# Keys and values of the context by seven block products instead of eight

### Which function is being tuned?

```python
q = jnp.einsum('bsd,hde->bhse', q_in, Wq)
k = jnp.einsum('btd,hde->bhte', k_in, Wk)     # k_in = context, 8 x 1601 x 512
v = jnp.einsum('btd,hde->bhte', v_in, Wv) + bv[None, :, None, :]
scores = jnp.einsum('bhse,bhte->bhst', q, k) * scale
p = jax.nn.softmax(scores, axis=-1)
o = jnp.einsum('bhst,bhte->bhse', p, v)
```

### What does the change do?

Each of the two projections of a half context (768 or 833 tokens) is cut into two by two blocks in tokens, in input features and in output features, and made by Winograd's form of Strassen's algorithm: seven block products in place of eight. GpSimd makes the sums of the context blocks (four per half) and, once, of the weight blocks. A job is now one product for 128 output features of keys (6 matmuls of 384 or 450 columns), or for two or one token tiles of values (12 or 6 matmuls of 256 columns); the 65 tokens that do not fill the blocks have jobs of their own ("rest"). Products that share a sum stay in the same PSUM bank and add up there: after each job the bank is copied out by ScalarE, or added to what was stored by VectorE, and the next job of that bank goes on accumulating. The jobs of one bank and the other alternate. A half context's keys come first, then its values, and the rounds of a batch take the first half for all four groups of heads, then the second. The context comes in four blocks per half from arrays laid out on the host as contiguous rows. The loads of the first feed-forward weights now wait for the last projection job. The core of the diff, new functions and the job plan:

```diff
+    SEGMENTS = range(7)
+    P2, P1, P6, P7, P4, P5, P3 = SEGMENTS
+    ADDED = (P1, P5, P3)
+    WITH_REST = (P2, P1, P5, P3)
+    QUADRANT = {P2: (0, 0), P1: (0, 0), P6: (0, 1), P7: (1, 1), P4: (1, 0), P5: (1, 1), P3: (0, 1)}
+    OPENS = (P2, P1, P5)
...
+    def job_us(job):
+        s, kind, u, m = job
+        if kind == "k":
+            return 1.2 if s % 2 and m in WITH_REST else 1.04
+        return {"a": 1.44, "b": 0.72, "rest": 2.1 if m else 0.7}[u]
+
+    def paired(s, kind):
+
+        units = (0, 1) if kind == "k" else ("a", "b")
+        return [(s, kind, u, m) for m in SEGMENTS for u in units]
+
+    def spread(jobs, slots):
+
+        total, done = sum(job_us(x) for x in jobs), 0.0
+        for job in jobs:
+            n, q = slots[min(len(slots) - 1, int((done + job_us(job) / 2) * len(slots) / total))]
+            PLAN[n + 1][q].append(len(JOBS))
+            JOBS.append(job)
+            SLOT.append((n, q))
+            done += job_us(job)
+
+    FIRST_JOBS = [(0, "k", u, m) for m in SEGMENTS for u in (0, 1)]
+    JOBS.extend(FIRST_JOBS)
+    SLOT.extend((-2, 0) for _ in FIRST_JOBS)
+    EARLY = range(6)
...
+    rests = [[(s, "v", "rest", m) for m in (0, 1)] if s % 2 else [] for s in range(NS)]
+    spread(paired(0, "v") + paired(1, "k") + rests[1] + paired(1, "v"), all_slots(range(-1, 3)))
+    for s_ in range(2, NS):
+        last_ = s_ == NS - 1
+        spread(paired(s_, "k") + rests[s_] + paired(s_, "v"), all_slots(range(4 * s_ - 5, 4 * s_ - 1)) + ([(NR - 5, q) for q in range(4)] + [(NR - 4, 0)] if last_ else []))
+    NJ = len(JOBS)
...
+    def job_bank(k):
+        return int(JOBS[k][2] in (1, "b", "rest"))
+
+    def job_owner(k):
+        s, kind, u, m = JOBS[k]
+        return "v" if (m == 1 if u == "rest" else m in ADDED) else "a"
...
+    def sp_context(sp, s):
+        for i, j, half in ((P2, 0, 1), (P1, 0, 0), (P7, 1, 0), (P4, 1, 1)):
+            sp.dma_start(x_f[s % 2][i][:, :, :].rearrange("p c t -> p (c t)"), quarter(s, j, half))\
+                .then_inc(sem(f"ctx_loaded{s % 2}"), 16)
...
+        for s in range(2, NS):
+            sp.wait_ge(sem("job_done"), ALL_OF[s - 2] + 1)
+            sp_context(sp, s)
...
+    def act_cast(act, s, i):
+
+        w = width_of(s, i)
+        act.wait_ge(sem("sums_ready"), s + 1)
+        if s == 0:
             act.wait_ge(sem("self_proj_done"), 2 * NC + NT)
-        if x >= 2:
-            act.wait_ge(sem("job_done"), LAST_JOB[x - 2] + 1)
-        act.copy(x_h[x % 2][:, :, 0:w], raw[x % 3][:, :, 0:w]).then_inc(sem("ctx_high"), 1)
-
-    def pool_split(pool, x):
-
-        w = GROUPS[LOADS[x][1]][1]
-        pool.wait_ge(sem("ctx_high"), x + 1)
-        for c in range(NC):
-            pool.tensor_tensor(x_l[x % 3][:, c, 0:w], raw[x % 3][:, c, 0:w], x_h[x % 2][:, c, 0:w].bitcast(F32), ALU.subtract)\
-                .then_inc(sem("ctx_low"), 1)
+        else:
+            act.wait_ge(sem("job_done"), LAST_USE[s - 1][i] + 1)
+        act.copy(x_h[i][:, :, 0:w], x_f[s % 2][i][:, :, 0:w]).then_inc(sem("ctx_high"), 1)
...
+    def pool_sums(pool, link, s):
+
+        f = [x[:, :, 0:W0] for x in x_f[s % 2]]
+        pool.wait_ge(sem(f"ctx_loaded{s % 2}"), 64 * (s // 2 + 1))
+        link(pool.tensor_tensor(f[P5], f[P7], f[P4], ALU.add))
+        link(pool.tensor_tensor(f[P7], f[P1], f[P7], ALU.subtract))
+        link(pool.tensor_tensor(f[P6], f[P5], f[P1], ALU.subtract))
+        if s % 2:
+            for dst, src in ((P5, P1), (P3, P2)):
+                link(pool.tensor_copy(x_f[1][dst][:, :, W0:WIDE], x_f[1][src][:, :, W0:WIDE]))
+        pool.tensor_tensor(f[P3], f[P2], f[P6], ALU.subtract).then_inc(sem("sums_ready"), 1)
+        pool.wait_ge(sem("sums_ready"), s + 1)
+
+    def pool_low(pool, s, i):
+        w = width_of(s, i)
+        pool.wait_ge(sem("ctx_high"), 7 * s + i + 1)
+        pool.tensor_tensor(x_l[s % 2][i][:, :, 0:w], x_f[s % 2][i][:, :, 0:w], x_h[i][:, :, 0:w].bitcast(F32), ALU.subtract)\
+            .then_inc(sem("ctx_low"), 1)
...
+    def pool_weight_sums(pool, link, m):
+
+        f = wb_f[m]
+        pool.wait_ge(sem(f"kv2_loaded{m}"), 64)
+        link(pool.tensor_tensor(f[:, P5], f[:, P7], f[:, P1], ALU.subtract))
+        link(pool.tensor_tensor(f[:, P7], f[:, P3], f[:, P7], ALU.subtract))
+        link(pool.tensor_tensor(f[:, P6], f[:, P3], f[:, P5], ALU.subtract))
+        pool.tensor_tensor(f[:, P4], f[:, P2], f[:, P6], ALU.subtract).then_inc(sem("weight_sums"), 1)
+        pool.wait_ge(sem("weight_sums"), m + 1)
+
+    def high_weights(act, m):
+
+        act.wait_ge(sem("weight_sums"), m + 1)
+        act.copy(wb_h[m][:, :, :, :], wb_f[m][:, :, :, :]).then_inc(sem("split_high"), 1)
+
+    def low_weights(eng, m):
+
+        eng.wait_ge(sem("split_high"), m + 1)
+        eng.tensor_tensor(wb_l[m][:, :, :, :], wb_f[m][:, :, :, :], wb_h[m][:, :, :, :].bitcast(F32), ALU.subtract)\
+            .then_inc(sem("split_low"), 1)
...
+    def pe_bank_copied(pe, k):
+
+        before = BEFORE[k]
+        if before is not None:
+            o = job_owner(before)
+            pe.wait_ge(sem(f"job_copied_{o}"), COUNTS[o][before])
+
+    def three_products(pe, out, i, s, stationary, moving, opens):
+
+        for c in (0, 1):
+            for n, (u, w) in enumerate((("h", "h"), ("h", "l"), ("l", "h"))):
+                m = pe.matmul(out, stationary(u, c), moving(w, c), start=opens and c == 0 and n == 0, stop=c == 1 and n == 2,
+                              skip_group_check=True)
+        return m
...
     def pe_project(pe, k):
 
-        job = JOBS[k]
-        x = job[1]
-        t0, w = GROUPS[LOADS[x][1]]
-        if k >= 2:
-            pe.wait_ge(sem("job_copied_v" if k % 2 else "job_copied_a"), k // 2)
-        pe.wait_ge(sem("ctx_low"), NC * (x + 1))
-        if job[0] == "k":
-            e = job[3] * P
-            for c in range(NC):
-                for n, (wt, xt) in enumerate(((wk_h, x_h[x % 2]), (wk_h, x_l[x % 3]), (wk_l, x_h[x % 2]))):
-                    m = pe.matmul(ring[k % 2][:, 0:w], wt[:, c, e:e + P], xt[:, c, 0:w],
-                                  start=c == 0 and n == 0, stop=c == NC - 1 and n == 2)
+        s, kind, u, m = JOBS[k]
+        out = ring[job_bank(k)]
+        pe_bank_copied(pe, k)
+        pe.wait_ge(sem("ctx_low"), 7 * s + max(operands_of(JOBS[k])) + 1)
+        if kind == "v":
+            pe.wait_ge(sem("split_low"), 2)
+
+        def x_part(i):
+            return {"h": x_h[i], "l": x_l[s % 2][i]}
+
+        def w_part(mat, i):
+            return {"h": wb_h[mat][:, i], "l": wb_l[mat][:, i]}
+
+        if kind == "k":
+            w, x, wt = width_of(s, m), x_part(m), w_part(0, m)
+            last = three_products(pe, out[:, 0:w], m, s, lambda q, c: wt[q][:, c, u * P:(u + 1) * P],
+                                  lambda q, c: x[q][:, c, 0:w], m in OPENS)
+        elif u == "rest":
+            rows = W1 - W0
+            parts = ((P1, 0, True),) if m == 0 else ((P2, 0, False), (P5, G, True), (P3, G, False))
+            for i, col, opens in parts:
+                x, wt = x_part(i), w_part(1, i)
+                last = three_products(pe, out[0:rows, col:col + G], i, s, lambda q, c: x[q][:, c, W0:W1],
+                                      lambda q, c: wt[q][:, c, :], opens)
         else:
-            i, half = job[3], job[4]
-            r, j, t = VTILES[i]
-            cols = slice(0, D) if half is None else slice(half * G, half * G + G)
-            t1 = BASES[r][j] + TILES[r][t][0] - t0
-            rows = tile_width(i)
-            for c in range(NC):
-                for n, (xt, wt) in enumerate(((x_h[x % 2], wv_h), (x_h[x % 2], wv_l), (x_l[x % 3], wv_h))):
-                    m = pe.matmul(ring[k % 2][0:rows, 0:cols.stop - cols.start], xt[:, c, t1:t1 + rows], wt[:, c, cols],
-                                  start=c == 0 and n == 0, stop=c == NC - 1 and n == 2)
-        m.then_inc(sem("job_done"), 1)
+            x, wt = x_part(m), w_part(1, m)
+            for t in ((0, 1) if u == "a" else (2,)):
+                col = (t % 2) * G
+                last = three_products(pe, out[:, col:col + G], m, s, lambda q, c: x[q][:, c, t * P:(t + 1) * P],
+                                      lambda q, c: wt[q][:, c, :], m in OPENS and t != 1)
+        last.then_inc(sem("job_done"), 1)
...
+    def job_evacuated(eng, copy, k):
+
+        s, kind, u, m = JOBS[k]
+        owner = job_owner(k)
+        eng.wait_ge(sem("job_done"), k + 1)
+        if u == "rest":
+            rows, t = slice(0, W1 - W0), value_tile(1, 0, 3)
+            upper, lower, bank_ = v[1][rows, t, G:2 * G], v[1][rows, t, 0:G], ring[job_bank(k)]
+            if m == 0:
+                copy(upper, bank_[rows, 0:G]).then_inc(sem("job_copied_a"), 1)
+                return
+            eng.wait_ge(sem("job_copied_a"), COUNTS["a"][written_before(k)])
+            copy(lower, bank_[rows, 0:G])
+            eng.tensor_tensor(upper, bank_[rows, G:2 * G], upper, ALU.add).then_inc(sem("job_copied_v"), 1)
```

(238 more changed lines are left out.)

345 lines of the change are left out of this document (156 added, 189 removed).

### What did one profiled run look like?

The page is one execution under the profiler, slowest core; times in us unless marked ns, Lnnn a source line. Parts: engine busy times, 40 slices in busy tenths (PEclk is TensorE's granted clock), DMA queues, the critical chain, the costliest instruction groups (busy, mean ns, idle before and its releaser), DMA issues.

```text
span 1507.9 us, 30335 instructions
## 1 busy us (share of the span) xinstructions
PE 1447.8 (96%) x13008; PEld 1075.4 (71%) x13008; DVE 753.4 (50%) x1293; ACT 567.6 (38%) x1184; POOL 253.9 (17%) x290
## 2 busy tenths in 40 slices
PE   8799899999999999999999998998989999999998
PEld 7579788887888887878888776786478754444444
DVE  6732332443544545445446457446976544444444
ACT  3323333343434343434344454452433133333332
POOL 1323222211111121111111230502061000000000
PEclk9899999999999999999999999999999999999999
DMA  7013111010101010101011136206000158888881
GB/s 265 2 47 101 44 47 43 22 47 22 47 23 42 26 43 22 47 22 47 23 43 47 43 110 228 78 0 251 1 3 30 47 227 348 347 349 348 348 348 65
DMA packets 48356, 159.99 MB, mean 106 GB/s; under 512 B 4577, under 2 KB 25057, under 8 KB 35937
## 3 DMA queue, kind: packets, MB, share of 16 engines
q1 hardware_dynamic: 48224, 158.06, 28.2%
HBM read 157.00 MB, written 1.05 MB: 105 GB/s over the span
## 4 chain that ended last, share of the span: by engine, by line
PE 87%; DVE 7%; ACT 2%; POOL 2%; issue 1%; DMA 1%; SPq 0%; DVEq 0%; ACTq 0%
PE ring L638 19%; PE ring L648 18%; PE ring L2012 8%; PE turnbank L684 6%; PE pv L2067 6%; PE pv L2012 4%; PE sc L665 4%; PE pv L703 3%; PE sc L1612 3%; PE sc L1180 3%; PE ring L1192 1%; POOL x_l L602 1%; PE sc L2083 1%; PE sc L469 1%; PE sc L394 1%
## 5 line engine op out<-in xcount | busy, mean ns | idle before, releaser
L602 POOL TENSOR_TENSOR x_l<-raw,x_h 128x384 fp32r<-128x384 f32 (+1 forms) x160 | 163.3, 1052 | 690.5 <-ACT x_h L595 690.5
L638 PE MATMUL ring<-x_h,wk_h 128*128 128x384 f32 (+1 forms) x512 | 187.2, 366 | 5.5 <-POOL x_l L602 5.5
L648 PE MATMUL ring<-wv_h,x_h 128*128 128x512 f32 (+2 forms) x520 | 191.5, 368 | 0.0
L792 ACT ACTIVATE prob<-sc,nm 128x384 f32<-128x384 f32 (+1 forms) x256 | 153.8, 611 | 98.4 <-DVE nm L886 56.6
L648 PE MATMUL ring<-wv_h,x_l 128*128 128x512 f32 (+2 forms) x520 | 181.7, 349 | 0.0
L648 PE MATMUL ring<-wv_l,x_h 128*128 128x512 f32 (+2 forms) x520 | 181.2, 348 | 0.0
L881 DVE TENSOR_REDUCE nm<-sc 128x2 f32<-128x898 f32 (+1 forms) x128 | 128.0, 1021 | 102.1 <-PE sc L665 102.1
L638 PE MATMUL ring<-x_h,wk_l 128*128 128x384 f32 (+1 forms) x512 | 177.5, 347 | 0.0
L638 PE MATMUL ring<-x_l,wk_h 128*128 128x384 f32 (+1 forms) x512 | 177.1, 346 | 0.0
L684 PE MATMUL turnbank<-ident,prob 128*128 128x128 f32 x880 | 137.0, 279 | 12.3 <-DVE pT L872 7.0
L872 DVE COPY pT<-turnbank 128x512 f32<-128x512 f32 x126 | 86.7, 688 | 101.2 <-PE turnbank L684 100.8
(11 more groups left out here) (505 smaller groups left out, 2359.7 us busy)
## 6 DMA issues: line engine op xcount, KB each, us to landing
w_raw<-in_ew SPq DMA_DIRECT2D x96, 1024.0 KB, 10.2
raw<-in_ctxT SPq DMA_DIRECT2D x30, 768.0 KB, 4.4
raw<-in_ctxT SPq DMA_DIRECT2D x10, 900.0 KB, 4.7
wf1b<-in_wf SPq DMA_DIRECT2D x1, 2560.0 KB, 10.5
wf2b<-in_wf SPq DMA_DIRECT2D x1, 2560.0 KB, 16.7
wf1a<-in_wf SPq DMA_DIRECT2D x1, 1536.0 KB, 9.5
wf2a<-in_wf SPq DMA_DIRECT2D x1, 1536.0 KB, 12.9
xin<-in_x SPq DMA_DIRECT2D x1, 1024.0 KB, 5.8
```

Of the source, the lines that this page charges most:

```text
L602: pool.tensor_tensor(x_l[x % 3][:, c, 0:w], raw[x % 3][:, c, 0:w], x_h[x % 2][:, c, 0:w].bitcast(F32), ALU.subtract)\
L638: m = pe.matmul(ring[k % 2][:, 0:w], wt[:, c, e:e + P], xt[:, c, 0:w], start=c == 0 and n == 0, stop=c == NC - 1 and n == 2)
L648: m = pe.matmul(ring[k % 2][0:rows, 0:cols.stop - cols.start], xt[:, c, t1:t1 + rows], wt[:, c, cols], start=c == 0 and n == 0, stop=c == ...
L792: act.activation(prob[:, i, 0:WIDTHS[r]], sc[:, i, score_columns(r)], ACT.Exp, bias=nm[:, b % 2, r, h:h + 1], accum_out=psum[:, b % 2, r, ...
```

### How fast was the old version?

| | |
|---|---|
| time, median of 3 runs | 1510.41 us (1509.5 to 1511.19) |
| time of the profiled execution | 1509.29 us |
| its span | 1507.9 us |
| TensorE busy | 1447.8 us (96%) |
| ScalarE / VectorE / GpSimd busy | 567.6 / 753.4 / 253.9 us |
| share of TensorE in the chain that ended last | 87% |

### What was predicted before the run?

TensorE was taken to bound the stage of the change: 1510 less 58 for matmuls, plus 16 for bank waits, plus 5 for the start and later loads, gives 1473 us, 8 times in 10 between 1453 and 1495.

### What happened to the run time?

Change in run time: -1.2%.

The kernel takes 1492.27 us (median, 1490.72 to 1492.69) beside 1510.72 us for the kernel before in the same comparison: ratio 0.9881, 95% interval 0.9869 to 0.9894, so about 18 us faster. Forecast were 37 us.

The account below looks back on a forecast made before the run.

Parts of the forecast that it names:

- the forecast reason: Projections and rounds: TensorE is busy for all 100.6 us of a batch, so matmul time removed shortens the kernel.
- 58 for matmuls: Key and value projections, eight batches: fewer or narrower matmuls remove 7.3 us a batch, 58 us in all.
- 16 for waits on banks: Projection outputs, 58 a batch instead of 29: TensorE waits for banks to be emptied, 2 us a batch, 16 in all.
- 5 for the start and for later feed-forward loads: Weight sums and first block sums ahead of the first products, and later feed-forward loads: about 5 us more.
- The feared case: Projection outputs: each of 464 holds TensorE by 0.2 us, 93 us in all, kernel 1545 us; chance of slower 0.09.

### Why was the prediction wrong?

The kernel became faster, as forecast, for the forecast reason, but by half of the amount. Before the change it took 1510.72 us, after it 1492.27; the forecast was 1473 us, as 1510 less 58 for matmuls, plus 16 for waits on banks, plus 5 for the start and for later feed-forward loads.

- **Main cause of the measured time: fewer matmul microseconds on the engine that bounds the stage.** TensorE is busy for 757.9 us in the stage of projections and rounds instead of 815.4, 57.4 us less, where 58 were counted. Making the matmuls of one of the seven products twice, with no other work, cost 62 us. The mechanism held, but that the size came so near is in part luck. In a repeated batch TensorE is busy for 6.1 us less (94.5 instead of 100.6), where 7.3 were counted, 49 us over eight batches; and about 5 us of the 57.4, by an estimate, are three stretches in which the kernel before was granted 0.57 to 0.63 of the clock and the kernel after 1.00.
- **Waits on the finer outputs, forecast 16 us: 21 us.** TensorE's idle time in the stage went from 22.5 to 43.5 us. In the repeated batches it is 3.9 us each instead of none, for banks not yet copied or added (1.6 us of it at the first job for the 65 remaining tokens) and for exponentials that ScalarE finished later. Of the right kind, a little too small. The feared case, in which each of the 464 outputs holds TensorE by 0.2 us, 93 us in all, did not come.
- **The step that failed: "weight sums and the first block sums ahead of the first products, and the later feed-forward loads, cost me about 5 us more".** The self-attention in front of the stage became 15.7 us longer. The forecast treated GpSimd's work there as time to be waited for by the first products only. It did not see that GpSimd also computes the rstd (one over the standard deviation) for self-attention's layer norm, and that its long instructions hold VectorE, whose norm steps lie on the path to the cross-attention's query product.
- **How much of that is shown.** GpSimd's 7.74 us subtraction for the low part of the value weights stretched VectorE's last norm step from 0.75 to 8.14 us. With that subtraction moved behind the norm the kernel took 1481.26 us, about 10 us less by the ratios; with it left in place but cut into seven instructions, 1484.08 us. The query product ended 9.1 us earlier with the subtraction moved: 7.4 us are TensorE's wait, and 1.7 us come from 12 matmuls that ran at half of the clock behind that wait. The Trainium skill, SBUF — State Buffer, section "Who interferes with whom", says that the SBUF ports which the two engines share are an exclusive lock, and that a VectorE instruction with two SBUF inputs contends with a GpSimd instruction that reads SBUF; the traces agree, 8.14 us against 0.75, and 1.67 us when the first one was short.
- **What stays open.** Even so the query product ends 6.6 us later than in the kernel before (107.4 against 100.8 us). GpSimd's subtractions for the first half context still run among VectorE's norm steps there. In the kernel after they delay the start of the last norm step by 6.0 us: the first rstd comes 3.8 us later because it stands behind three of them, and two norm steps beside them take 2.1 us more. Moving the rstd ahead of them alone gave 1489.97 us, not separable from 1492.27: three steps then took 2.2 us each instead of 0.75. None of the runs took the subtractions out of the self-attention, so this part is counted out from the traces, not isolated.
- **The later feed-forward loads.** The stretch behind the stage is 2.3 us longer than before, but no wait for a load shows in it: TensorE is idle there for 20.3 us instead of 22.5, and busy for 4.4 us longer on the same 3740 matmuls, at a mean granted clock of 0.98 instead of 0.99. No run put the loads back, so that they cost nothing is read from the trace alone; why the clock was lower stays open.

The size of the miss adds up: 10.7 us too little for the start, 5 for the waits, 2.3 behind the stage, and 0.6 too much for the matmuls, which would be more without the luck above; together 18.6 of the 19 us.

### What carries over to other kernels?

When a change moves arithmetic to an engine that looks idle, price it twice: its own duration, and what it does to an engine that its instructions can hold up, while that one is on the path. Look at the stage where the new work lands and not only at the stage that the change is for: an engine's average load over the stage of interest (here 43% for GpSimd in a repeated batch) says nothing of the 10 us in front of it. Where such work can wait, move it behind the last step on the path. Where it must stand there, cut it into short instructions, which bounds what any one of them can hold; here that gained about 8 us, the move about 10.

### What did the runs show of the hardware?

- In these traces VectorE and GpSimd exclude each other for whole instructions when both read two tensors from SBUF, in both directions. A weight sum on GpSimd that took 1.30 us elsewhere took 3.22 us when VectorE had begun a 2.29 us subtraction 0.2 us earlier:

```profile
24.33 2.29 DVE L259 TENSOR_TENSOR w_lo<-w_in,w_hi 128x2048 fp32r<-128x2048 f32 x1
```

```profile
24.55 3.22 POOL L689 TENSOR_TENSOR wb_f<-wb_f 128x512 f32<-128x512 f32 x1
27.84 1.30 POOL L690 TENSOR_TENSOR wb_f<-wb_f 128x512 f32<-128x512 f32 x1
```

- VectorE's additions of a PSUM bank to a stored tile did not suffer from it: 558 ns on average in the repeated batches, with GpSimd busy 43% of the time, against 556 ns for a plain copy of a bank before. They read one tensor from SBUF and one from PSUM.
- Seven GpSimd instructions of 512 elements took 9.71 us where one of 3584 took 7.74: the cut that freed VectorE cost GpSimd 2 us.
- A wait of TensorE can cost more than its length: in the kernel after, 7.4 us without a matmul were followed by 4.98 us at a granted clock of 0.50 (1.2 GHz), in which 12 matmuls took 3.84 us; without that wait the same 12 took 2.10 us at 1.00 (2.4 GHz).
